# First attention of a four-layer network: side work regrouped around the transposes, the opening reordered, diagonals built earlier

### What is the reference?

```python
attn = einsum('bhnsd,bhnkd->bhnsk', qs * scale, keys_of_4_regions)   # 64 x 256 per head and region
score, index = top_k(attn, 256 // 8)
out = einsum('bhnsk,bhnskd->bhnsd', softmax(score), v_sel)
out = out + lepe          # depthwise 3x3 convolution of v
x = x + (out_w @ out + out_b)
...
x = x + conv3x3(group_norm(x), sign(w))        # the last layer
```

### What does the change do?

There are four parts. PE does two pieces of a side job ahead of the four turns and one behind each, in place of three ahead and one behind each of the first three. SP gathers the queries and keys of regions 0 and 1 ahead of any values, and only the values wait until all values are stored; DVE no longer waits for that, and ACT waits later. PE makes the scores of region 1 ahead of the second side job, and ACT copies them ahead of that job's result; the buffer `xrest` moves to another place in scratch. DVE builds the two sets of diagonals for the next layer between the norm of region 47 and the last one, in place of behind the attention.

```diff
 # sp_gather0
+            def rows(r, v):      # the four value transfers of region r
             sp.sem_inc(passed, 1)
-            for r in range(VS):
-                gather(r, r % 2, r, r >= 2, False)
+            for r in range(2):
+                gather(r, r % 2, r, False, False, values=False)
+            sp.wait_ge(*v_out[0].at(img, 16 * R0))
+            sp.sem_inc(passed, 1)
+            for r in range(2):
+                rows(r, r)
+            for r in range(2, VS):
+                gather(r, r % 2, r, True, False)
...
 # pe_attend0, region
                 if aside:
-                    for k in range(3):
+                    for k in range(2):
                         aside(k)
                 for j in range(TILES):
                     turn(r, j)
-                    if j < 3 and aside:
-                        aside(3 + j)
+                    if aside:
+                        aside(2 + j)
...
 # pe_attend0, opening
             for j in range(TILES):
                 score(0, 0, j)
-            for k in range(PIECES):
-                lepe(1, 0, 1, k)
             pe.wait_ge(*kq_in[1].at(img, 80))
             for j in range(TILES):
                 score(1, 1, j)
+            for k in range(PIECES):
+                lepe(1, 0, 1, k)
...
 # act_attend0, opening
-            act.wait_ge(*v_out[0].at(img, 16 * R0))
...
-            evac_lepe(1, 0, 1)
             for j in range(TILES):
                 copy(1, 1, j, again=False)
+            evac_lepe(1, 0, 1)
+            act.wait_ge(*v_out[0].at(img, 16 * R0))
...
 # dve_attend0
-            dve.wait_ge(*v_out[0].at(img, 16 * R0))
...
             norm(REG0 - 2, 1)
+            dve.wait_ge(*side_mm.at(img, JOBS))
+            dve.wait_ge(*y_out[1].at(img, 32 * SLOTS[1]))
+            dve.sem_inc(passed, 1)
+            dve_diag(dve, 1, g_w)
+            dve_diag(dve, 2, g1_w, diag_g1)
             invert(REG0 - 1, 0)
             norm(REG0 - 1, 0)
```

More of the change, by code:

```diff
@@ L222, in build_blocks @@
         pt = carve(2 * 2 * P).rearrange("p (s c n) -> p s c n", s=2, c=2)
+        xrest = carve(2 * CHUNK).rearrange("p (q y x) -> p q y x", q=2, x=W)
         best = carve(2 * TILES * KEPT).rearrange("p (s j n) -> p s j n", s=2, j=TILES)
@@ L228, in build_blocks @@
         osb = carve(TILES * HD).rearrange("p (j d) -> p j d", j=TILES)
-        xrest = carve(2 * CHUNK).rearrange("p (q y x) -> p q y x", q=2, x=W)
         assert top[0] <= base_attn - REG2 * TOPK, (top[0], base_attn)
@@ L485, in sp_project @@
             sp.wait_ge(*qk_out[l].at(img, 32 * R))
-            sp.wait_ge(*v_out[l].at(img, 16 * R))
         def numbers(engine, at, n, limit):
@@ L493, in sp_gather0, with gather @@
         def sp_gather0(sp, img):
-            def gather(r, s, v, wait, wait_v):
+            def gather(r, s, v, wait, wait_v, values=True):
                 ids = numbers(SP, r * TOPK, TOPK, REG0)
@@ L503, in gather @@
                     sp.wait_ge(*pv_done.at(img, r - VS + 1))
+                    sp.sem_inc(passed, 1)
+                for t in range(TOPK if values else 0):
+                    sp.dma_start(vg[64 * (t % 2):64 * (t % 2) + 64, v, t // 2], v_dram[bass.ds(ids[t], 1)].rearrange("r t c -> (r t) c")).then_inc(v_in[v].sem, 16)
+            def rows(r, v):
+                ids = numbers(SP, r * TOPK, TOPK, REG0)
                 for t in range(TOPK):
@@ L1218, in act_attend0 @@
                 copy(0, 0, j, again=False)
-            evac_lepe(1, 0, 1)
             for j in range(TILES):
                 copy(1, 1, j, again=False)
+            evac_lepe(1, 0, 1)
+            act.wait_ge(*v_out[0].at(img, 16 * R0))
+            act.sem_inc(passed, 1)
             act_first(act, img, 0)
@@ L2102, in _ @@
                 dve_attend0(dve, img)
[L2103 to L2107, removed]
                 dve_output(dve, img, 0)
```

### Where does the old version spend its time?

One profiled execution on the slowest core, in us unless ns is written; L12 is line 12 of the kernel. 1 busy time (PEld: TensorE's weight loads), 2 busy tenths in 40 slices (PEclk: granted clock), 3 DMA queues, 4 the chain that ended last, 5 costly groups with the idle time before them and its releaser, 6 DMA issues. The chain is left out here.

```text
span 13426.4 us, 285997 instructions
## 1 busy us (share of the span) xinstructions
PE 11266.7 (84%) x84552; PEld 7389.4 (55%) x84552; DVE 9711.3 (72%) x27618; ACT 5358.4 (40%) x14853; POOL 4458.6 (33%) x5472
## 2 busy tenths in 40 slices
PE   6889788897888878888788887889878898788978
PEld 3655446554565545655456554565546555465546
DVE  4988469884697847977479774897649976498851
ACT  3642246423463235632356222562226522365222
POOL 1225322353223432234322433224332243322532
PEclk8989889898898988989899998989988899898998
DMA  3110421004210052100522005210051101411022
GB/s 84 54 33 1 107 84 55 26 1 126 73 55 20 1 134 71 54 14 7 134 69 63 1 21 134 62 56 1 31 135 57 50 1 43 131 54 44 1 67 69
DMA packets 1125689, 746.73 MB, mean 56 GB/s; under 512 B 584307, under 2 KB 1069891, under 8 KB 1120451
## 3 DMA queue, kind: packets, MB, share of 16 engines
q1 hardware_dynamic: 937714, 574.36, 15.4%
q10 hardware_dynamic: 137680, 80.36, 2.1%
q0 software_dynamic: 49152, 77.26, 2.0%
HBM read 522.58 MB, written 208.75 MB: 54 GB/s over the span
## 5 line engine op out<-in xcount | busy, mean ns | idle before, releaser
L1588 DVE MATCH_REPLACE8 scratch<-scratch 128x256 f32<-128x256 f32 x6272 | 2493.4, 408 | 0.0
L1584 DVE MAX8 scratch<-scratch 128x8 f32<-128x256 f32 x6272 | 2182.7, 410 | 341.5 <-ACT scratch L1173 338.6
L1802 POOL TENSOR_TENSOR scratch<-scratch 128x256 f32<-128x256 f32 x1568 | 1140.4, 727 | 3264.6 <-ACT scratch L1181 3264.6
L1746 DVE TENSOR_TENSOR scratch<-scratch,bank 128x2240 f32<-128x2240 f32 x448 | 1112.5, 2483 | 287.9 <-ACT scratch L1308 152.0
L966 PE MATMUL bank<-w3s,xnp 128*120 128x256 bf16 x9072 | 1129.9, 275 | 155.1 <-ACT diag_g L1145 58.9
L966 PEld LDWEIGHTS bank<-w3s,xnp 128*120 128x120 bf16 x9072 | 986.5, 136 | 295.7 <-issue 295.7
L668 PE MATMUL bank<-mat,scratch 128*128 128x128 f32 x3136 | 712.4, 312 | 443.5 <-POOL scratch L1802 429.2
L1185 ACT ACTIVATE scratch<-bank 128x256 f32<-128x256 f32 x1568 | 595.5, 380 | 1137.9 <-PE bank L668 1087.4
L546 POOL DMA_DIRECT2D xnp<-v_dram x1536 | 796.8, 519 | 721.1 <-PE bank L908 327.5
L695 PE MATMUL bank<-vpad,diag 128*128 128x448 f32 x2016 | 996.9, 631 | 22.7 <-ACT att L1193 15.9
L1308 ACT ACTIVATE scratch<-bank 128x448 f32<-128x448 f32 x336 | 182.6, 543 | 1842.3 <-PE bank L833 1842.3
(11 more groups left out here) (251 smaller groups left out, 24018.8 us busy)
## 6 DMA issues: line engine op xcount, KB each, us to landing
scratch<-k_dram SPq DMA_DIRECT2D x1568, 64.0 KB, 1.9
scratch<-v_dram SPq DMA_DIRECT2D x1568, 64.0 KB, 2.1
xnp<-v_dram POOLq DMA_DIRECT2D x1536, 49.0 KB, 2.6
scratch<-k_dram SPq DMA_DIRECT2D x768, 49.0 KB, 2.5
diag_g<-k_dram SPq DMA_DIRECT2D x768, 49.0 KB, 2.5
scratch<-in_x SPq DMA_DIRECT2D x63, 448.0 KB, 8.0
res_dram<-att SPq DMA_DIRECT2D x16, 1568.0 KB, 6.9
q_dram<-scratch SPq DMA_DIRECT2D x56, 448.0 KB, 2.5
```

The lines of the kernel that those rows point to most:

```text
L1584: dve.max(best[:, s, j, 8 * k:8 * k + 8], src[:, j]).then_inc(step, 1)
L1588: dve.match_replace(rem[:, s, j], best[:, s, j, 8 * k:8 * k + 8], src[:, j], REMOVED).then_inc(step, 1)
L1746: m = dve.tensor_tensor(prod[p], coef[p], bank[:, p, 0:A1].unsqueeze(1).to_broadcast([P, TERMS, A1]), ALU.mult)
L1802: pool.tensor_tensor(ee[:, j, :], ee[:, j, :], er[:, j, :], ALU.subtract).then_inc(kept.sem, 1)
```

### How long did it take before?

| what | value |
|---|---|
| time, median of three runs | 13437.48 us (13433.64 to 13444.06) |
| the profiled execution: time, span | 13428.11 us, 13426.4 us |
| busy over the whole span | PE 84%, DVE 72%, ACT 40%, POOL 33% |
| second image: DVE's first maximum of the attention, start | 1864.20 us |
| second image: last norm of the attention on DVE, start | 2482.63 us |
| second image: two sets of diagonals behind it | 3.61 us and 3.62 us |
| second image: first two outputs leave the banks at / first addition on DVE at | 2488.61 and 2490.36 us / 2491.19 us |
| second image: DVE waits for copied scores in the attention | 42.1 us in 8 waits, the longest 15.9 us |

### What was expected?

VectorE's search for the 32 largest scores sets the first attention's pace, except where ScalarE's copies come late behind TensorE's taps. Laps 60, less head 11, plus tail 5, gave 54 us gain: 13384 us, range 13355 to 13425.

### What happened to the run time?

Change in run time: -0.66%.

The kernel after takes 13349.15 us (13340.68 to 13361.07), the kernel before 13439.33 us in the same comparison: a ratio of 0.9934, interval 0.9917 to 0.9951. One execution of a kernel further down (two pieces ahead of the turns, none behind the last) took 21864.83 us at a mean granted clock of 0.624 and is left out of its ratio.

A forecast was written before the change was run, and what follows sets the result against it.

The forecast's parts named there:

- the laps' term: First attention, five laps per image with a wait for late copied scores: gain 7.5 us per image, 60 us in eight.
- a lap gains 1.5 us: Two depthwise regions of a lap: one tap of 0.75 us fewer ahead of the first turn in each shortens ScalarE's stalls.
- The head: Opening of the attention: side job waits some 3 us for second keys and scores; cost 1.4 us per image, 11 us.
- win part back at the faster clock: Opening's side job of 9.40 us: part of its some 3 us delay returns as more taps run at the faster clock.
- The tail: End of attention: diagonals fit partly into 5.15 us idle, TensorE paces the output product; gain 0.6 us per image, 5 us.
- The dropped waits on stored values: Opening, gathering of queries and keys: dropping these waits gains nothing, as the indices come later.
- the tap that went behind the last turn: Regions with a depthwise job: the tap moved there delays only value products that have slack.

### Why was the prediction wrong?

The prediction had the direction and the place right, but forecast 54 us where 90 us came, below its range. Three terms were mis-sized, one of them in sign; the laps' term is the one that put the time out of the range.

**The main cause: the taps ahead of the turns got shorter by more than the taps that were moved.** In the two regions of a lap with a depthwise job, ScalarE waits for TensorE's first turn, and VectorE then waits for ScalarE's copied scores. With the new order of the side pieces alone (two ahead of the turns and one behind each, all else as before) the kernel took 13305.76 us against 13436.98 us, 131 us less, more than the whole change. In laps 1 to 4 VectorE's waits fell from 3.84 to 0.98 us per lap, that is 2.86 us, and the two stretches of taps ahead of the turns from 12.04 to 9.25 us, that is 2.79 us: what they lose is what the lap gains. In lap 0 the waits fell by 4.1 us. That is 15.5 us per image and 124 us in eight, where the prediction had 7.5 and 60.

**The step that failed: "a lap gains 1.5 us".** The prediction priced one tap of 0.75 us in each of the two regions and took TensorE's speed in the lap as given; the laps 1 to 4 gained 2.86 us each. In the second region the stretch shrank by 2.38 us (6.42 to 4.04). The tap is 0.75 us of it: with twelve products at the full clock the stretch took 4.79 us, with ten 4.04. The other 1.63 us are the clock. In lap 2 of the second image before, the granted clock was 0.55 as this stretch began, after TensorE had stood idle for 1.89 us and then done short products; with a tap behind the last turn of the region ahead it was 1.00, in all 48 cases of the eight images. In the first region the tap brought only 0.41 us, as the clock there fell from 0.86 to 0.78; why it fell isn't shown. The row with 6.55 us for twelve products, beside 5.63 us for the same twelve in the region before it, stood in the trace of the kernel before: two durations of one operation were the sign of a second term.

The clock's share was shown by itself: eight small products that nothing reads, behind the last turn of the first region of each lap and with no tap moved, brought the second stretch to 4.79 us at clock 1.00 and the time from 13444.0 to 13409.32 us. But a piece behind the last turn isn't all that the gain needs. With two pieces ahead and none behind the last turn, only 12 of 32 second stretches in laps 1 to 4 ran at the full clock, and still the ratio to the kernel before was 0.9918. Taps and clock add up; a strict split of the 131 us isn't settled, since each order of the pieces also moves the clock in the first region. And with three pieces ahead and one behind the last turn, the second stretch was faster too (5.14 us), but the time stayed the same (ratio 0.9992), as the first stretch then began later and took longer (6.06 us in place of 5.62) and VectorE waited 1.5 us ahead of region 3 of a lap: the piece behind the last turn paid only together with one piece fewer ahead.

By the Trainium skill, page "TensorE: Matmul & The Clock Gate", Part 1 (The HAM clock gate), the throttled state is the default and activity releases it. The trace agrees in direction, 0.55 behind the idle stretch and 1.00 with products put there. With two pieces ahead and none behind the last turn, nearly the same idle time (1.19 and 1.20 us) stood ahead of second stretches that began at 0.50 and at 1.00, so the length of that gap alone doesn't decide.

**The head was forecast to cost 11 us; in the attention it costs some 20, and in the whole time 44.** The reason held: the second depthwise job now waits for the second keys and scores, and ScalarE's first span waits for it. In the second image the job began 3.27 us later, counted from VectorE's first maximum. But the job, which was to win part back at the faster clock, ran at 0.74 in place of 0.77 and took 9.71 us in place of 9.40, and from region 0 to region 2 it is 2.43 us longer, where 1.4 us were forecast. With the diagonals back behind the attention, the changed kernel keeps the new order of the pieces, the new opening and the new place of the buffer `xrest`; it took 13350.22 us, against 13305.76 us with the new order alone. Its attention is 2.45 us longer in each image, 20 us in all; the other 24 us lie in the stretch between two attentions, and no run shows their cause.

**The tail was forecast to gain 5 us; its own stretch got about 10 us longer, which the whole time doesn't show.** The prediction let the diagonals fit partly into an idle gap of 5.15 us; behind the attention they had taken 3.6 us a set. Ahead of the last norm both sets took 9.6 us in place of 7.2, and the last norm came 10.39 us behind the one before, in place of 9.44; with the diagonals put back behind the attention, the time from the norm of region 47 to the last addition of the output was 36.43 us per image in place of 37.67. The kernel's time was then 13350.22 us, beside 13349.15 with them ahead of the last norm, so this loss is read from the stretch alone. In the trace seven of the 36 products took from 0.41 to 1.07 us, and each of them overlapped an operation of GpSimd (its products of 0.73 to 0.80 us, its fills of 0.20 to 0.35 us); the others took about 0.27 us. By the Trainium skill, page "SBUF — State Buffer", Terms (shared port pair), VectorE and GpSimd arbitrate for a pair of ports that one of them holds for a whole instruction; the trace agrees, since the three of those products that lay beside one GpSimd product each ended 0.07 to 0.09 us behind it. No run took GpSimd's work away from there, so this stays argued. The late norm then left TensorE idle for 1.40 us in place of 0.53, and the output product ran at the half clock for its first 5.8 us in place of 3.7.

By whole times the parts add up to 131 us for the pieces, less 44 for the opening and nothing for the tail: 87 us, against 90 us measured. By the stages of the traces, the attention and the tail give 88 us. The two ways put the cost in different places: the stretch between two attentions, which the change leaves alone, took from 988 to 1001 us in single images.

**What held.** The dropped waits on stored values gained next to nothing: in the second image the first queries were asked for 2.19 us behind the request for the indices (2.44 us before). And with two pieces ahead, the tap that went behind the last turn delayed nothing that shows in the lap's waits.

### What carries over to other kernels?

Before pricing a moved piece of TensorE's work, compare the durations of the same group in its different places: 5.63 and 6.55 us for the same twelve products were here the sign of a lower granted clock in one place, and a change to the order may win or lose that too. Work that waits for nothing is best put where TensorE would stand idle just ahead of a stretch that others wait for, and ahead of that stretch there should be as little as possible. An idle gap of one engine isn't free for any work: look at what the other engines do in it, and what stands right behind it.

### What did the runs show of the hardware?

- A short stretch of small products can go with a higher clock in the next long one: with eight products of 64 columns (1.90 us) put into TensorE's idle time, the stretch of depthwise taps behind them ran at clock 1.00 in place of 0.74 in the mean. The same stretch in the first region of each lap fell from 0.86 to 0.76, so the clock that is won in one place can be lost in another.
- VectorE's multiplication of 128 x 128 by one number per partition took 0.27 us alone and up to 1.07 us beside GpSimd's operations.
- ScalarE stood 2.0 to 2.3 us at each turn of its loop over the laps (24 turns in eight images) with nothing in the profile that it waited for, in the kernel before and after alike.
